# A pair-attention kernel on eight cores: two output halves joined by VectorE and stored from 64 partitions, last exponentials summed in a second pass, scores 9 and 10 a step sooner

## The diff under test

The two partial outputs are added on VectorE, across two groups of 64 partitions, into a column of 64 partitions that the store then reads; before, a matmul with a 0/1 matrix added them, a copy took the result out of PSUM as one row, and the store read that one partition. The last exponentials no longer accumulate their sum as they are made; a second ScalarE pass over them does. The scores of steps 9 and 10 come behind unit (11, 2) rather than (12, 1). The sums of the first stage go to other PSUM columns and behind unit (14, 1), set 0 comes behind the scores of steps 11 to 13 rather than ahead of them, VectorE's order at the end follows that, and the turn of the last field moves one unit on.

```diff
+LAST_TURNED_AT = (0, 1)
-SET_AHEAD_OF_SCORES, SET_BEHIND_SCORES = {(14, 0): 0, (15, 0): 2}, {(14, 1): 1}
-SCORES_AT = {(4, 1): (0, 1, 2), (7, 1): (3, 4, 5), (10, 1): (6, 7, 8), (12, 1): (9, 10),
+SET_AHEAD_OF_SCORES, SET_BEHIND_SCORES = {(15, 0): 2}, {(14, 0): 0, (14, 1): 1}
+SCORES_AT = {(4, 1): (0, 1, 2), (7, 1): (3, 4, 5), (10, 1): (6, 7, 8), (11, 2): (9, 10),
              (14, 0): (11, 12, 13), (15, 0): (14,)}
+SUMS_WITH_SET = 1
...
-        y = sb("y", [1, ROWS])
+        y = sb("y", [ROWS, 1])
...
+        def sums_ps(g):
+            m0, m1 = steps_summed(g)
+            n = QUADS * (m1 - m0)
+            return s_ps[:, BANKF - n:BANKF] if g == 0 else scores_ps(SUMMED[g][1])[:, QUADS * m0:QUADS * m1]
...
-            sp.dma_start(out.rearrange("b o -> o b"), y[:, :]).then_inc(y_stored, 16)
+            sp.dma_start(out, y[:, :]).then_inc(y_stored, 16)
...
@@ pool_set, on TensorE
-                elif k == 0 or k > EARLY_SETS:
-                    pe.wait_ge(inv_ready, 1 if k == 0 else 2)
+                elif k > EARLY_SETS:
+                    pe.wait_ge(inv_ready, 2)
+                elif k == 0:
+                    pe.wait_ge(max_ready, SIDES * (EARLY + 1))
+                    pe.wait_ge(exp_done, EXPS[EARLY])
                 else:
                     pe.wait_ge(pool_read, k)
+                if k == SUMS_WITH_SET + 1:
+                    pe.wait_ge(inv_ready, 1)
@@ TensorE's order
-                    if n == 0 and u == 0:
+                    if (n, u) == LAST_TURNED_AT:
                         turn_last()
...
                     if (n, u) in SET_BEHIND_SCORES:
+                        if SET_BEHIND_SCORES[n, u] == SUMS_WITH_SET:
+                            pe.wait_ge(pool_read, SUMS_WITH_SET)
+                            spread_sums(0)
                         pool_set(SET_BEHIND_SCORES[n, u])
-                    if n == EARLY_FOLD_AT - 1 and u == 1:
-                        spread_sums(0)
...
-            pe.wait_ge(y_parts_ready, 1)
-            pe.matmul(y_ps, y_parts[:, :], row_of[:, :], start=True, stop=True).then_inc(y_done, 1)
@@ ScalarE
-                               accum_out=own_sum[:, LAST:LAST + 1]).then_inc(exp_done, 1)
+                               ).then_inc(exp_done, 1)
+                act.wait_ge(exp_done, EXPS[LAST])
+                act.activation(exps_again[:, :], exps[:, :], ACT.Copy, accum_out=own_sum[:, LAST:LAST + 1]
+                               ).then_inc(last_summed, 1)
...
+                    if (n, u) == LAST_TURNED_AT:
+                        copy_last()
                     if (n, u) not in BY_VECTOR:
                         relu(n, u)
-                    if n == 0 and u == 0:
-                        copy_last()
@@ VectorE
             for n in range(2, STEPS):
-                if n == EARLY_FOLD_AT + 1:
-                    invert_sums(0)
                 products(n)
...
+            row_max(MIDDLE)
             pool_weigh(0)
-            row_max(MIDDLE)
             pool_sum(0)
-            pool_weigh(1)
             fold(MIDDLE)
+            pool_weigh(SUMS_WITH_SET)
+            add_parts(STAGES[LATE][0], (0,))
+            invert_sums(0)
             pool_sum(1)
-            add_parts(STAGES[LATE][0], (0,))
             add_parts(STAGES[LATE][0], (1,))
...
-            dve.wait_ge(y_done, 1)
-            dve.tensor_copy(y[:, :], y_ps).then_inc(y_ready, 1)
+            dve.wait_ge(y_parts_ready, 1)
+            dve.tensor_tensor(y[:, :], y_parts[0:ROWS, :], y_parts[ROWS:P, :], ALU.add).then_inc(y_ready, 1)
```

More of the change, by code:

```diff
@@ L121, in build @@
         exps = sb("exps", [P, HALF])
+        exps_again = sb("exps_again", [P, HALF])
         pick = sb("pick", [P, STRIPS, PAIR_ROWS, P])
@@ L186, in build @@
         own_sums_ready = sem("own_sums_ready")
+        last_summed = sem("last_summed")
         last_sums_ready = sem("last_sums_ready")
@@ L204, in build @@
         y_parts_ready = sem("y_parts_ready")
-        y_done = sem("y_done")
         y_ready = sem("y_ready")
@@ L254, in build @@
         l2_ps = spread_ps(1)[:, 0, 0:H2 // SIDES]
-        y_ps = m_ps[0:1, 0:ROWS]
         EXPS = (2, 4, 6, 7)
@@ L408, in spread_sums @@
                 at = slice(QUADS * m0, QUADS * m1)
-                pe.matmul(scores_ps(last)[:, at], ones[:, :], own_sums[:, at], start=True, stop=True).then_inc(sums_done, 1)
+                pe.matmul(sums_ps(g), ones[:, :], own_sums[:, at], start=True, stop=True).then_inc(sums_done, 1)
             def turn_opening(i):
@@ L605, in exp_last @@
                 act.wait_ge(max_ready, SIDES * (LAST + 1))
-                act.activation(exps[:, :], scores_ps(LAST)[:, 0:HALF], ACT.Exp, bias=neg_max[:, LAST:LAST + 1],
-                               accum_out=own_sum[:, LAST:LAST + 1]).then_inc(exp_done, 1)
+                act.activation(exps[:, :], scores_ps(LAST)[:, 0:HALF], ACT.Exp, bias=neg_max[:, LAST:LAST + 1]
+                               ).then_inc(exp_done, 1)
+                act.wait_ge(exp_done, EXPS[LAST])
+                act.activation(exps_again[:, :], exps[:, :], ACT.Copy, accum_out=own_sum[:, LAST:LAST + 1]
+                               ).then_inc(last_summed, 1)
             def take_last_sums():
                 m0, m1 = STAGES[LAST]
-                act.wait_ge(exp_done, EXPS[LAST])
+                act.wait_ge(last_summed, 1)
                 act.wait_ge(row_of_ready, 1)
@@ L705, in invert_sums @@
                 dve.wait_ge(sums_done, g + 1)
-                dve.reciprocal(inv_sum[:, at], scores_ps(SUMMED[g][1])[:, at]).then_inc(inv_ready, 1)
+                dve.reciprocal(inv_sum[:, at], sums_ps(g)).then_inc(inv_ready, 1)
             def pooled_rows(k):
```

## The computation

```python
row, col = np.triu_indices(33, k=1)                 # 528 pairs of the 33 embeddings
inner = x[:, row] * x[:, col]                       # x: 512 x 33 x 128, gathered from 33 tables
fm = relu(einsum('bpd,ad->bpa', inner, attn_W) + attn_b)
scores = einsum('ba,bpa->bp', gnn_feature, fm)
attn = softmax(scores, axis=1)
attn_output = einsum('bp,bpd->bd', attn, inner) * 100.0
h = concat([gnn_feature, attn_output, gnn_feature], axis=1)
h = maximum(h @ W_top1 + b_top1, 0)                 # 384 -> 512
h = maximum(h @ W_top2 + b_top2, 0)                 # 512 -> 256
y = h @ W_top3                                      # 256 -> 1
```

## The kernel as it stood

| what | us |
|---|---|
| median of 3 runs | 96.54 (95.56 to 96.56) |
| profiled execution: its time | 96.42 |
| profiled execution: span of the slowest core | 94.6 |
| spans of the 8 cores | 92.8 to 94.6 |
| TensorE busy | 87.7 (93%) |
| VectorE busy | 80.0 (85%) |
| ScalarE busy | 58.7 (62%) |
| GpSimd busy | 39.5 (42%) |
| granted TensorE clock, mean of each core | 0.998 to 1.0 |

### Profiler output for the unedited kernel

The page is one execution under the profiler, slowest core; times in us unless marked ns, Lnnn a source line. Parts: engine busy times, 40 slices in busy tenths (PEclk is TensorE's granted clock), DMA queues, the critical chain, the costliest instruction groups (busy, mean ns, idle before and its releaser), DMA issues.

```text
span 94.6 us, 1980 instructions; the slowest of 8 cores (92.8 to 94.6 us)
## 1 busy us (share of the span) xinstructions
PE 87.7 (93%) x786; PEld 54.5 (58%) x786; DVE 80.0 (85%) x133; ACT 58.7 (62%) x96; POOL 39.5 (42%) x31
## 2 busy tenths in 40 slices
PE   3959959899999999999999999899999999999991
PEld 3944525465655666556666556456655655465870
DVE  0769299999999999999999799977997768979921
ACT  6004098698893898856889938993882782830020
POOL 2678325898996397993566400082000000000000
PEclk9999999999999999999999999999999999999999
DMA  1111201001201010011001069231510030200000
GB/s 13 37 43 42 55 0 35 0 28 28 55 0 31 3 31 0 28 33 29 19 12 28 0 195 383 81 72 27 50 18 0 0 50 12 27 5 2 7 0 0
DMA packets 4328, 3.50 MB, mean 37 GB/s; under 512 B 2812, under 2 KB 3580, under 8 KB 4320
## 3 DMA queue, kind: packets, MB, share of 16 engines
q1 hardware_dynamic: 3712, 2.20, 9.9%
q0 software_dynamic: 608, 1.18, 4.6%
HBM read 3.01 MB, written 0.35 MB: 36 GB/s over the span
## 4 chain that ended last, share of the span: by engine, by line
PE 71%; DVE 13%; issue 4%; DMA 4%; ACT 2%; another core or an unknown queue 2%; DVEq 0%; ACTq 0%
PE banks L356 52%; PE banks L393 8%; DVE inner L644 7%; PE banks L447 4%; DMA open_rows<-in_table,idx 2%; PE banks L430 2%; DMA idx_in<-in_ids 2%; DVE last_pooled L735 2%; ACT attn_lines L598 1%; PE banks L387 1%; PE banks L501 1%; PE banks L534 1%; ACT rel L585 1%; PE banks L466 1%
## 5 line engine op out<-in xcount | busy, mean ns | idle before, releaser
L356 PE MATMUL banks<-inner,params 128*64 128x264 f32 x512 | 60.4, 389 | 1.1 <-DVE inner L644 0.7
L585 ACT ACTIVATE rel<-banks,shift,size 128x528 f32<-128x528 f32 x60 | 47.0, 791 | 15.0 <-PE banks L356 12.2
L356 PEld LDWEIGHTS banks<-inner,params 128*64 128x64 f32 x512 | 35.5, 137 | 23.0 <-DVE inner L644 2.4
L644 DVE TENSOR_TENSOR inner<-e_t 128x1056 f32<-128x1056 f32 (+1 forms) x36 | 39.1, 1127 | 1.0 <-ACT e_t L563 0.9
L314 POOL DMA_INDIRECT rows<-in_table,idx x16 | 27.3, 1707 | 13.5 <-ACT rel L585 11.8
L661 DVE SCALAR_TENSOR_TENSOR fm<-rel,turn_sign 128x528 f32<-128x528 f32 x30 | 22.9, 799 | 0.9 <-ACT rel L585 0.9
L393 PE MATMUL banks<-fm,diag 128*32 128x264 f32 x120 | 7.9, 391 | 0.1
L472 PE MATMUL banks<-ident 128*128 128x128 f32 x30 | 5.7, 348 | 1.5 <-POOL ident L309 1.5
L339 POOL TENSOR_TENSOR w_gnn<-w 128x512 f32<-128x512 f32 x1 | 2.7, 2674 | 8.6 <-DMA head<-in_head_rows 8.6
L472 PEld LDWEIGHTS banks<-ident 128*128 128x128 f32 x30 | 5.1, 255 | 1.9 <-POOL ident L309 1.5
L598 ACT ACTIVATE attn_lines<-banks,neg_max 64x264 f32<-64x264 f32 x6 | 3.1, 513 | 4.1 <-DVE neg_max L681 4.0
(11 more groups left out here) (69 smaller groups left out, 46.0 us busy)
## 6 DMA issues: line engine op xcount, KB each, us to landing
w<-in_W_top SPq DMA_DIRECT2D x1, 768.0 KB, 6.1
w<-in_W_top SPq DMA_DIRECT2D x1, 512.0 KB, 7.4
rows<-in_table,idx POOLq DMA_INDIRECT x16, 3.3
band_scratch<-attn_lines SPq DMA_DIRECT2D x2, 110.2 KB
band<-band_scratch SPq DMA_DIRECT2D x4, 37.1 KB, 2.8
head<-in_head_rows SPq DMA_DIRECT2D x1, 128.0 KB, 8.2
band_scratch<-attn_lines SPq DMA_DIRECT2D x2, 61.2 KB
params<-in_attn_params SPq DMA_DIRECT2D x1, 98.0 KB, 3.2
```

Of the source, the lines that this page charges most:

```text
L356: mm = pe.matmul(x_ps[HALF_P * j:HALF_P * (j + 1), at % X_GROUPS, h, 0:HALF], attn_w_t[:, HALF_P * p:HALF_P * (p + 1)], inner[:, n % SLOTS ...
L585: act.activation(rel[:, n % SLOTS, a, p, :, :], x_ps[:, at % X_GROUPS, :, 0:HALF], ACT.Relu, bias=shift[:, p, c:c + 1], scale=size[:, p, c ...
L644: dve.tensor_tensor(inner[:, n % SLOTS, h, q0:q0 + nq, :].rearrange("p q (i k) -> p q i k", k=HALF_HOPS), flat(e_t[:, :, :], at, [[ROWS * ...
```

## Measured

Change in run time: +6.3%.

The changed kernel takes 102.42 us (101.53 to 105.67, 4 runs) against 96.44 us (95.56 to 96.56, 4 runs). The ratio is 1.063, with a 95% interval of 1.056 to 1.069: slower by 6 us.

A forecast was written before the change was run, and what follows sets the result against it. TensorE, 93% busy, was taken to bound the kernel up to the last scores, then TensorE and VectorE alternating. Terms 0.4 + 0.1 + 0.35 - 0.3, about 0.55 us less, gave 95.9 us, range 95.0 to 96.8.

The forecast's parts named there:

- the store of the output: At the kernel's end: 64 pieces of 4 bytes from 64 partitions; issue and landing 0.2 to 0.4 us longer.
- the 64-piece store costs 1.2 us or more: Strongest way to slower: costlier end store, TensorE's idle only moves later; about 97.2 us; slower by over 1% had 0.10.
- the gap of 0.41: TensorE idles 0.41 us after unit matmuls end at 60.54 us, because ScalarE is late with a ReLU.
- Adding the two halves on VectorE instead of by a matmul and a copy: At the end, one small addition replaces matmul, release and copy from 92.47 to 93.05 us: 0.35 us less.
- The last exponentials released 0.1 sooner: Without the accumulator read, released near 84.85 us instead of 84.94; spreading matmuls had waited 0.19 for them: 0.1 us less.
- Scores of steps 9 and 10 sooner: Behind unit (11, 2), scores can start at 59.25 to 59.6 us and fill TensorE's idle 0.41: about 0.4 us less.
- Moving the first pooled set (set 0) behind the scores of steps 11 to 13, and the first stage's sums behind a later unit: Changes TensorE's order, not its work, and takes a wait off VectorE, not the bottleneck there: no gain.

## Afterwards

### Why the prediction was wrong

The main cause of the 6 us is the store of the output as 64 pieces of 4 bytes that lie side by side in DRAM. With that store and the addition ahead of it put back to the old form, and all else of the change kept, the kernel took 96.2 and 97.0 us instead of 102.4; with the new end alone in the old kernel it took 101.2, where the old kernel takes 96.4. From the issue of the store to the end of the span are 1.5 us with one row and 6.8 to 8.1 us (7.6 in the middle) with 64 pieces, and every engine is idle meanwhile.

**The step that failed: the store of the output, of which the prediction said "issue and landing should take 0.2 to 0.4 longer".** They took 6.1 longer on the median core. The issue alone took 0.27 of that (0.53 us instead of 0.26), so the forecast left the landing as it was. It named no transfer that this was read from. The nearest ones in the kernel before, 32 pieces of 132 bytes from SBUF to SBUF, land in 1.7 to 2.5 us, but their target is not DRAM. Runs show what the landing depends on: the same 64 pieces of 4 bytes landed in 1.7 us when they went side by side into SBUF, in 1.7 us when they went to DRAM 512 bytes apart, in 1.6 to 2.6 us at 64 bytes, in 3.6 to 5.1 us at 16 bytes, and in 6 to 15 us side by side. In the changed kernel the packets themselves are over 1.5 us after the issue; then 5.5 us pass before the completion comes. The Trainium skill, "DMA: Bandwidth & Descriptors", under "Anatomy of one DMA", which describes a transfer issued from GpSimd, puts the fixed cost mostly in waiting for the receipt of the writes and warns that with DRAM as target this can be a surprisingly long delay. The trace of this store, which SyncE issues, agrees that the wait lies behind the last packet: 5.5 us without a packet. The Trainium skill, "DMA: Bandwidth & Descriptors", under "Specifications", says that transfers under 512 bytes are done by reading, changing and writing back. No run here shows the mechanism, and 4-byte pieces that stand 256 bytes apart were as quick as those into SBUF, so small size by itself does not cost the 6 us. What inside the memory takes the time, and whether the eight cores hold each other up, is not settled.

**The rival "the 64-piece store costs 1.2 us or more, and the gap of 0.41 only moves to a later wait on the parts of step 13 or on a pooled set, which gives about 97.2 us".** It was the right way to slower in both halves. Its store is five times too small (6.1 us). Its wait came: 1.07 us on the parts of step 13 in the changed kernel, where the first pooled set was moved too, and 0.18 to 0.55 us on a pooled set on three cores with the scores alone moved. The range of 95.0 to 96.8 and the 10% for slower rested on the small size of the store.

**Adding the two halves on VectorE instead of by a matmul and a copy: 0.35 less.** This was right. From the last scores to the finished output took 0.39 us less with the addition in both pairs of kernels that differ in it. The store that goes with it costs some 15 times as much.

**The last exponentials released 0.1 sooner.** Right: with the old end kept, the stretch from the last scores to the finished output shrank from 10.75 to 10.66 us.

**Scores of steps 9 and 10 sooner: 0.4 less.** By itself this step gave about 0.3: alone in the old kernel it moved the start of the last scores from 24.50 to 24.15 to 24.33 us after VectorE begins to add the parts of step 10, on seven cores of eight (24.60 on the eighth). The mechanism was right, and the idle 0.41 us of TensorE was filled; a part of it went into the waits for the first pooled set named above.

**Moving the first pooled set (set 0) behind the scores of steps 11 to 13, and the first stage's sums behind a later unit: "nothing". This failed as well.** In the changed kernel the last scores start at 25.1 instead of 24.5, counted from the same point, so this part costs about 0.9 against the gain of 0.3. The prediction argued that TensorE's order changes and not its work, and that VectorE is not the bottleneck there. But the pooled set of 0.94 us ahead of the scores had been filling the time in which VectorE finished the parts of step 13. With the set behind the scores, TensorE arrives at 70.7 us and idles 1.07 us until 71.8, and here VectorE is the bottleneck. That the new places of set and sums are the cause is read from the traces (with only scores 9 and 10 moved, the scores of steps 11 to 13 take 1.55 to 1.77 us, where they take 1.54 without any wait, so at most 0.2 us of the wait is there); putting the set or the sums alone back was not tried.

Why VectorE was not quicker, although it no longer waits for the sums: from step 13's products at 59.1 us to the parts of step 13 at 71.75 it worked without a pause, and an addition of 128x512 on GpSimd held it up. On each of the eight cores of the changed kernel one of its instructions in this stretch took 1.0 to 1.1 us longer than undisturbed. That is as much as TensorE's wait. In the kernel before the same hold-up did no harm: VectorE had to wait for the sums anyway, 1.00 us on the three cores where it was not held up, and its parts of step 13 start at +12.8 on all eight cores. So it takes the new order and the hold-up together to make the wait of 1.07 us; by these figures it would all but go if GpSimd's addition stood elsewhere, which is an estimate and was not tried.

### What to carry to other kernels

- Before a store is split over partitions, look at where the pieces fall in DRAM: 64 pieces of 4 bytes side by side landed in 6 us and more, where with one row the kernel was over 1.5 us after the issue. A matmul and a copy (0.4 us more than the addition), or a small transfer through SBUF (1.7 us), that makes one row first is cheap beside that.
- Borrow a landing time only from a transfer with the same target memory and the same layout there: the same 64 pieces took 1.7 or 7 us, and the count of pieces said nothing of it.
- Work of an engine that stands ahead of a wait is often what hides it. Before moving it, work out when the wait's other side will be ready.

### What the runs showed of the hardware

- Most of a DMA's time can lie behind its last packet: 80 packets done within 1.5 us of the issue, completion 7.0 us after it.
- 64 pieces of 4 bytes to DRAM: 1.6 to 1.7 us to landing at 256 bytes apart and more, 1.6 to 2.6 at 64, 3.6 to 5.1 at 16, 6.0 to 15.2 side by side. The slow times do not grow evenly with the count: 8.9 to 11.6 us for 32 pieces, 1.4 to 6.9 for 16.
- A GpSimd addition of 128x512 and VectorE's instructions from SBUF hold each other up. On the slowest core of the changed kernel, VectorE's two additions, begun at 61.90, took 2.46 us with GpSimd's starting at 62.07 and taking 1.72; undisturbed the two take 1.43. On other cores it was two products (3.51 us instead of 2.42) or a copy (1.36 instead of 0.28). On three cores of the kernel before it was GpSimd that stood back: VectorE's additions took 1.43 and GpSimd's 2.6 to 2.7, where it took 1.3 at the least. Who stands back is not settled by these starts: in other kernels the additions also took 2.46 with GpSimd's starting up to 0.2 us ahead of them. The Trainium skill, "SBUF — State Buffer", under "SBUF: two separate sides", describes a port pair that the two engines lock for a whole instruction while the other stands still. The traces agree that one of them stands still, by 1.0 to 1.1 us here.
